# A four-layer graph network on one core: third edge stage sums equal source rows per pair of tiles instead of per group of four

### Which function is being tuned?

```python
def _L2_gnn_ref(h, edge_index, edge_attr, eW1, eb1, eW2, eb2, nW1, nb1, nW2, nb2):
    row, col = (edge_index[0], edge_index[1])          # src, dst
    e_in = jnp.concatenate([h[row], h[col], edge_attr], axis=1)
    m = jax.nn.silu(e_in @ eW1 + eb1)
    m = jax.nn.silu(m @ eW2 + eb2)
    agg = jax.ops.segment_sum(m, row, num_segments=h.shape[0])
    n_in = jnp.concatenate([h, agg], axis=1)
    out = jax.nn.silu(n_in @ nW1 + nb1) @ nW2 + nb2
    return out
# ...
h = jnp.maximum(_layernorm(x, axis=-1), 0.0)
x = x + _L2_gnn_ref(h, edge_index, edge_weight1, ...)
```

### What does the change do?

In the third edge stage the equality matrix and the sums cover tiles 0 and 1 and tiles 2 and 3 apart: six blocks in place of ten. An edge is then "first" within its pair of tiles. The target rows for that (`pair_row`) are computed in the first edge stage beside `src_row`: for tiles 2 and 3 two comparisons against the keys of tile 2, and of tiles 2 and 3, give the rank within the pair. As the two pairs of a group may now both add to one row, GpSimd issues the scatters of a pair only after those of the pair ahead have landed, and the order is: gathers of tiles 0 and 1, scatters of tiles 0 and 1 of group g - 4, gathers of tiles 2 and 3, scatters of tiles 2 and 3. Two buffers of the second edge stage share their space to make room.

```diff
--- before.py
+++ after.py
@@ -241,6 +241,7 @@
         g.src = keep("src_key", [P, ET])
         g.dst = keep("dst_key", [P, ET])
         g.src_row = keep("src_row", [P, ET])
+        g.pair_row = keep("pair_row", [P, ET])
         g.spare = keep("spare", [P, J])
         g.ef = a["edge_attr_16"]
         g.src_index = keep("src_index", [P, ET], I32)
@@ -715,7 +716,7 @@
     return b if s.ring == RING else (RING * i + b) % s.ring
 
 
-def pool_edges(pool, s, g_, layer, used, lead=4, extra=0, held=()):
+def pool_edges(pool, s, g_, layer, used, lead=4, extra=0, held=(), by_pairs=False):
 
 
 
@@ -739,18 +740,29 @@
                                         bass.IndirectOffsetOnAxis(ap=index[:, grp * J + j:grp * J + j + 1], axis=0)
                                         ).then_inc(s.gathered[grp % s.ring], 16)
 
-    def scatter(grp):
-        if grp >= 1:
-            pool.wait_ge(s.scattered, grp * (16 * J))
+    def scatter(grp, lo=0, hi=J):
+        if grp >= 1 or lo > 0:
+            pool.wait_ge(s.scattered, 16 * (grp * J + lo))
         else:
             all_zeroed(pool, g_, layer)
-        pool.wait_ge(s.to_ready, grp + 1)
-        pool.wait_ge(s.total_ready, grp + 1)
+        if lo == 0:
+            pool.wait_ge(s.to_ready, grp + 1)
+            pool.wait_ge(s.total_ready, grp + 1)
         settle()
         at = grp % s.totals
-        for j in range(J):
+        for j in range(lo, hi):
             pool.indirect_dma_start(table[:, :], bass.IndirectOffsetOnAxis(ap=s.to[:, at, j:j + 1], axis=0),
                                     s.total[:, at, j, :], None, compute_op=ALU.add).then_inc(s.scattered, 16)
+
+    if by_pairs:
+        for grp in range(EDGE_GROUPS + lead):
+            for lo in (0, 2):
+                if grp < EDGE_GROUPS:
+                    gather(grp, lo, lo + 2)
+                if grp >= lead:
+                    scatter(grp - lead, lo, lo + 2)
+        pool.wait_ge(s.scattered, 16 * J * EDGE_GROUPS)
+        return
 
     scattered = 0
     for grp in range(EDGE_GROUPS):
@@ -814,7 +826,7 @@
     return t[:, at:at + (j + 1) * P]
 
 
-def first_rows_in_steps(dve, s, g_, across, w, chain, keep=None, into=None):
+def first_rows_in_steps(dve, s, g_, across, w, chain, keep=None, into=None, keep_pairs=None):
 
 
 
@@ -835,9 +847,19 @@
             if j == J - 1:
                 chain.done(ins)
             yield
+        if keep_pairs is not None:
+            for k, n in ((2, 1), (3, 2)):
+                ins = dve.scalar_tensor_tensor(out=w.pair_junk[:, (k - 2) * P:(k - 2 + n) * P],
+                                               in0=across[:, 0, 2 * P:(2 + n) * P], scalar=s.key[:, b % 2, k:k + 1],
+                                               in1=g_.before[:, GROUP - n * P:GROUP], op0=ALU.is_equal, op1=ALU.mult,
+                                               accum_out=w.pair_rank[:, k - 2:k - 1])
+            chain.done(ins)
         chain.done(dve.tensor_tensor(w.first[:, :], s.key[:, b % 2, :], g_.spare[:, :], ALU.subtract))
         yield
         chain.wait(dve, grp)
+        if keep_pairs is not None:
+            chain.done(dve.scalar_tensor_tensor(out=w.pair_first[:, :], in0=w.pair_rank[:, :], scalar=1.5,
+                                                in1=w.first[:, 2:4], op0=ALU.is_lt, op1=ALU.mult))
         chain.done(dve.scalar_tensor_tensor(out=w.row[:, :], in0=w.rank[:, :], scalar=1.5, in1=w.first[:, :],
                                             op0=ALU.is_lt, op1=ALU.mult))
         yield
@@ -845,6 +867,9 @@
         chain.done(dve.tensor_tensor(w.row[:, :], w.row[:, :], g_.spare[:, :], ALU.add))
         yield
         chain.wait(dve, grp)
+        if keep_pairs is not None:
+            dve.tensor_scalar(keep_pairs[:, grp * J:grp * J + 2], w.row[:, 0:2], 0.0, None, ALU.add)
+            dve.tensor_tensor(keep_pairs[:, grp * J + 2:grp * J + 4], w.pair_first[:, :], g_.spare[:, 2:4], ALU.add)
         if keep is not None:
             dve.tensor_scalar(keep[:, bass.ds(grp * J, J)], w.row[:, :], 0.0, None, ALU.add)
 
@@ -855,8 +880,8 @@
     return of_group
 
 
-def first_rows(dve, s, g_, across, w, chain, keep=None):
-    return whole(first_rows_in_steps(dve, s, g_, across, w, chain, keep))
+def first_rows(dve, s, g_, across, w, chain, keep, keep_pairs):
+    return whole(first_rows_in_steps(dve, s, g_, across, w, chain, keep, None, keep_pairs))
 
 
 def whole(work):
@@ -868,22 +893,27 @@
 
 
 ROW_STEPS = 5
+PAIR_STEPS = 2
 
 
 def row_space(sb, junk=True):
     q = Parts()
-    q.junk = sb("junk", [P, BLOCKS]) if junk else None
+    if junk:
+        q.junk = sb("junk", [P, BLOCKS])
+        q.pair_junk = sb("pair_junk", [P, 3 * P])
+        q.pair_rank = sb("pair_rank", [P, 2])
+        q.pair_first = sb("pair_first", [P, 2])
     q.rank = sb("rank", [P, J])
     q.first = sb("first", [P, J])
     q.row = sb("row", [P, J])
     return q
 
 
-def known_rows(dve, s, g_):
+def known_rows(dve, s, rows):
 
     def of_group(i, b):
         total_free(dve, s, i, b)
-        dve.tensor_scalar(s.to[:, total_slot(s, i, b), :], g_.src_row[:, bass.ds((RING * i + b) * J, J)], 0.0, None,
+        dve.tensor_scalar(s.to[:, total_slot(s, i, b), :], rows[:, bass.ds((RING * i + b) * J, J)], 0.0, None,
                           ALU.add).then_inc(s.to_ready, 1)
     return of_group
 
@@ -918,6 +948,24 @@
         for k in range(j, J):
             ins = pe.matmul(to(j), pairs(s.equal[:, b % 2, :], k)[:, j * P:(j + 1) * P], messages(k),
                             start=(k == j), stop=(k == J - 1))
+    return ins
+
+
+def pair_block(t, j, k, count=1):
+
+    at = (k // 2 * 3 + k % 2 + j % 2) * P
+    return t[:, at:at + count * P]
+
+
+def sums_over_pairs(pe, s, b, to, messages):
+
+
+
+    for j in range(J):
+        last = j // 2 * 2 + 1
+        for k in range(j, last + 1):
+            ins = pe.matmul(to(j), pair_block(s.equal[:, b % 2, :], j, k), messages(k), start=(k == j),
+                            stop=(k == last))
     return ins
 
 
@@ -986,7 +1034,7 @@
 
             @block.vector
             def _(dve):
-                norm_chain, row_chain = Chain(norm_steps, NORM_STEPS), Chain(row_steps, ROW_STEPS)
+                norm_chain, row_chain = Chain(norm_steps, NORM_STEPS), Chain(row_steps, ROW_STEPS + PAIR_STEPS)
                 score_chain = Chain(score_steps, 1)
                 dve.memset(msg[:, :, :, D:D + 1], 1.0).then_inc(ones_set, 1)
 
@@ -1032,7 +1080,7 @@
 
                 in_turn(EDGE_GROUPS, [
                     (3, stage_key(dve, s, g.src)), (2, moment), (3, add_scores),
-                    (3, first_rows(dve, s, g, across, r, row_chain, keep=g.src_row)), (3, clip),
+                    (3, first_rows(dve, s, g, across, r, row_chain, g.src_row, g.pair_row)), (3, clip),
                     (3, select(dve, s, across, alpha, alpha_ready))], RING)
                 rest_of_constants(dve, g, q, p_rest[:, 0, :], p_rest[:, 1, :])
 
@@ -1148,7 +1196,8 @@
 
         x_rows = sb("x_rows", [P, RING, J, D])
         feat = sb("feat", [P, RING, J * 16])
-        featT = sb("featT", [17, GROUP])
+        feat_space = sb("featT", [P, GROUP])
+        featT = feat_space[0:17, :]
         added = sb("added", [P, J, D])
         msg = sb("msg", [P, 2, J, D])
         w = norm_space(sb, J)
@@ -1176,7 +1225,7 @@
         base = s.rows[0][:, :, :, 0:D]
         guard = sb("guard", [P, NR, J])
         inv = sb("inv", [P, NR, J])
-        stats = sb("row_stats", [P, NR, J, 6])
+        stats = feat_space[:, 0:NR * J * 6].rearrange("p (g j k) -> p g j k", j=J, k=6)
         spot = sb("row_spot", [P, 1])[0:1, 0:1]
         diff = sb("mean_diff", [P, QUAD * J])
         both = sb("mean_sum", [P, NR // QUAD, QUAD * J])
@@ -1772,7 +1821,7 @@
 
             @block.gpsimd
             def _(pool):
-                pool_edges(pool, s, g, 2, used=(h_turned,), held=AHEAD)
+                pool_edges(pool, s, g, 2, used=(h_turned,), held=AHEAD, by_pairs=True)
 
             @block.vector
             def _(dve):
@@ -1785,9 +1834,11 @@
                     dve.wait_ge(spread_out[b], 32 * (i + 1))
                     if beyond(i, b, 2):
                         dve.wait_ge(s.summed, grp - 1)
-                    for j in range(J):
-                        ins = dve.tensor_scalar(pairs(s.equal[:, b % 2, :], j), across[:, b, 0:(j + 1) * P],
-                                                s.key[:, b % 2, j:j + 1], None, ALU.is_equal)
+                    for k in range(J):
+                        lo = k // 2 * 2
+                        ins = dve.tensor_scalar(pair_block(s.equal[:, b % 2, :], lo, k, k + 1 - lo),
+                                                across[:, b, lo * P:(k + 1) * P], s.key[:, b % 2, k:k + 1], None,
+                                                ALU.is_equal)
                     ins.then_inc(s.equal_ready, 1)
 
                 def moment(i, b):
@@ -1826,7 +1877,7 @@
 
                 in_turn(EDGE_GROUPS, [
```

(6 more changed lines are left out.)

### Where does the old version spend its time?

One profiled execution on the slowest core, in us unless ns is written; L12 is line 12 of the kernel. 1 busy time (PEld: TensorE's weight loads), 2 busy tenths in 40 slices (PEclk: granted clock), 3 DMA queues, 4 the chain that ended last, 5 costly groups with the idle time before them and its releaser, 6 DMA issues. The chain is left out here.

```text
span 4149.6 us, 67857 instructions
## 1 busy us (share of the span) xinstructions
PE 3063.0 (74%) x17579; PEld 2506.9 (60%) x17579; DVE 2876.3 (69%) x12398; ACT 2171.1 (52%) x4662; POOL 2726.6 (66%) x2270
## 2 busy tenths in 40 slices
PE   1553344337776888869999999799996788874899
PEld 1543333326665555546666666589996677764798
DVE  3876666459998999965555555466664788865577
ACT  1332222215555888865455455366664555542798
POOL 6777777867777555775666667524344788887443
PEclk8666666657777999989999999999998788886899
DMA  8444444467777888755666666577874333333786
GB/s 334 94 92 92 92 91 92 75 155 216 214 221 188 224 227 227 250 167 121 145 153 147 149 149 154 110 237 244 245 245 150 46 43 43 43 42 32 244 273 231
DMA packets 440750, 653.05 MB, mean 157 GB/s; under 512 B 75786, under 2 KB 229534, under 8 KB 439288
## 3 DMA queue, kind: packets, MB, share of 16 engines
q1 hardware_dynamic: 282344, 468.85, 34.7%
q0 software_dynamic: 156800, 154.58, 25.0%
q10 hardware_dynamic: 1296, 26.16, 1.5%
HBM read 364.71 MB, written 284.62 MB: 156 GB/s over the span
## 5 line engine op out<-in xcount | busy, mean ns | idle before, releaser
L752 POOL DMA_INDIRECT sums<-edges_total,edges_scatter_to x588 | 931.5, 1584 | 343.0 <-issue 181.3
L738 POOL DMA_INDIRECT edges_rows<-sums,src_index x588 | 575.2, 978 | 208.1 <-issue 174.4
L919 PE MATMUL edges_p_tail<-edges_msg,edges_equal 128*128 128x256 f32 (+1 forms) x1960 | 381.2, 357 | 79.1 <-DVE edges_equal L901 40.9
L919 PEld LDWEIGHTS edges_p_tail<-edges_msg,edges_equal 128*128 128x128 f32 x1960 | 341.5, 220 | 158.2 <-issue 72.7
L752 POOL DMA_INDIRECT sums<-held_rows,edges_scatter_to x196 | 326.7, 1667 | 165.8 <-DMA sums<-held_rows,edges_scatter_to 98.3
L155 DVE BATCH_NORM_STATS2 edges_stats<-edges_rows 128x6 f32<-128x128 f32 x852 | 190.1, 281 | 332.4 <-DMA edges_rows<-in_x,dst_index 256.2
L1047 PE MATMUL edges_p_turned<-ident,edges_rows 128*128 128x128 f32 x196 | 53.8, 428 | 481.7 <-ACT edges_rows L205 481.7
L2243 POOL DMA_INDIRECT dst_rows_ahead<-sums,dst_index x196 | 185.3, 946 | 323.1 <-SPq L2228 272.7
L205 ACT ACTIVATE edges_rows<-edges_rows,edges_shift,edges_rstd 128x128 f32<-128x128 f32 x852 | 341.8, 480 | 93.3 <-DMA x_src<-edges_rows 59.0
L1047 PEld LDWEIGHTS edges_p_turned<-ident,edges_rows 128*128 128x128 f32 x196 | 34.3, 212 | 491.0 <-ACT edges_rows L205 491.0
L1808 DVE SCALAR_TENSOR_TENSOR edges_m<-edges_weights_across,eW1w,edges_p_first 128x512 f32<-128x512 f32 x98 | 73.2, 747 | 263.4 <-PE edges_p_first L1852 263.4
(11 more groups left out here) (308 smaller groups left out, 8899.8 us busy)
## 6 DMA issues: line engine op xcount, KB each, us to landing
sums<-zeros SPq DMA_DIRECT2D x192, 264.0 KB
nodes_x<-sums SPq DMA_DIRECT2D x196, 256.0 KB, 3.3
nodes_t<-sums SPq DMA_DIRECT2D x98, 512.0 KB, 3.7
sums<-late_first_zeros ACTq DMA_DIRECT2D x9, 2838.0 KB, 36.3
sums<-zeros SPq DMA_DIRECT2D x192, 133.0 KB
sums<-zeros SPq DMA_DIRECT2D x192, 132.0 KB
edges_t<-sums SPq DMA_DIRECT2D x98, 258.0 KB, 4.5
nodes_t<-sums SPq DMA_DIRECT2D x98, 258.0 KB, 2.9
```

The costliest lines, as they stand in the source:

```text
L738: pool.indirect_dma_start(rows[:, grp % s.ring, j, :], None, of[:, :], bass.IndirectOffsetOnAxis(ap=index[:, grp * J + j:grp * J + j + 1], ...
L752: pool.indirect_dma_start(table[:, :], bass.IndirectOffsetOnAxis(ap=s.to[:, at, j:j + 1], axis=0), s.total[:, at, j, :], None, compute_op= ...
L919: ins = pe.matmul(to(j), pairs(s.equal[:, b % 2, :], k)[:, j * P:(j + 1) * P], messages(k), start=(k == j), stop=(k == J - 1))
```

### What were the times without the change?

| | |
|---|---|
| median of 3 runs | 4163.96 us (4155.33 to 4168.69) |
| profiled execution, its own time | 4151.35 us |
| span of the profile | 4149.6 us |
| first edge stage, 90 to 870 us | GpSimd busy 616.14 us with 522 instructions, VectorE 502.24, TensorE 331.31 |
| third edge stage, 2200 to 2400 us | TensorE busy 190.66 us, GpSimd 135.26, VectorE 115.47, ScalarE 99.21; DMA share 0.67, 150 GB/s |
| granted TensorE clock there | 1.00 |
| first and last of the sums of that stage | L919 from 1885.6 us; the last copy ahead of them at 2675.0 us |

### What was predicted before the run?

TensorE was taken to bound the third edge stage at 16.5 us a group, with GpSimd taking over at 15.1; -59 - 6 + 5 = -60 us gave 4104 us, and the prediction was 4102 us, range 4078 to 4142.

### Did it help?

New time over old: 1.0109, so slower.

| | before | changed |
|---|---|---|
| median | 4162.99 us (4 runs) | 4211.34 us (4 runs) |
| ratio | | 1.0109 (95% interval 1.0085 to 1.0132) |
| profiled span | 4149.6 us | 4211.3 us |
| third edge stage: first to last copy of messages by ScalarE | 1884.9 to 2675.0 = 790.1 us | 1903.6 to 2729.4 = 825.8 us |
| last scatter of the stage, after the last such copy | 2688.24 - 2675.0 = 13.2 us | 2746.23 - 2729.4 = 16.8 us |

The kernel became about 1.1% slower. Most of the loss stands in the stage that the change was about: 35.7 us, and 3.6 more behind it.

A forecast was written before the change was run, and what follows sets the result against it.

The forecast's parts named there:

- TensorE's gain is 1.8 us per group: Third edge stage: six products in place of ten drop 8 of 20 records, 1.8 us, giving a TensorE period of about 14.75 us.
- GpSimd takes over the pace once pairs wait for each other: Third edge stage: GpSimd's mean group rises from 13.9 to 15.1 us with waits; against 16.5 before, 59 us saved over 42 groups.
- A landing takes 3.7 us in the mean, so a group with four gathers waits 1.6 us: GpSimd, third edge stage: two gathers between pairs cover 2.9 us, so a light group waits twice, 1.6 us in all.
- The strongest way to the other side: GpSimd's scatters: 5 us mean landings, 2.1 us wait a pair, period 17.0 us, about 4180 us; slower overall given 0.05.
- The groups after the last gather save 6 us: End of the third edge stage: groups behind the last gather were to save another 6 us.
- one more wait at the end costs 3 us: End of the third edge stage: the last pair of scatters waits once more, adding 3 us.
- The additions to the first edge stage cost some 2 us: First edge stage: two comparisons and three small VectorE operations per group, with GpSimd the limit, add some 2 us at its end.

### Why was the prediction wrong?

A faster kernel was forecast (4102 us), and a slower one was measured: 4211.34 us against 4162.99, a ratio of 1.0109 (1.0085 to 1.0132). The main cause is a wait that the change brings in: the second pair of a group's four scatters must wait until the first pair has landed. With sums, order of instructions and bytes kept and the second pair sent to another table, so that it need not wait, the kernel took 4107.46 us.

- *TensorE's gain is 1.8 us per group.* Right. The sums fell from 4.55 to 2.83 us, and without the wait a group takes 14.81 us (14.75 forecast). That gain is there only while TensorE sets the pace.
- *GpSimd takes over the pace once pairs wait for each other.* Right. The group's period became GpSimd's: 17.47 us in the changed kernel, and 17.53 with the old sums of ten products and the new order and wait alone (4206.32 us). Those two agree although TensorE has 1.8 us less to do in one of them: the saving bought nothing.
- *A landing takes 3.7 us in the mean, so a group with four gathers waits 1.6 us.* This is the step that failed. The landing was not one number. As GpSimd sees it, the second pair's takes 3.1 us or less and the first pair's about 7.1, and the two gathers behind each pair cover 2.9 of that. Such a group has 7.14 + 3.09 us of gaps where 2.9 + 2.9 us were needed anyway: 4.4 us of new wait, a cost of 12.6 + 4.4 = 17.0 us. With one group of eight gathers and 17.7 us in four, the mean is 17.2; 17.5 was measured and 15.1 forecast. Over the stage that is 790.1 to 825.8 us in place of a gain.
- *Why 7 us.* The 3.7 us were estimated from landings in other surroundings: a quiet stretch (3.15 us) and the second edge stage (5.03 us). What sets the landing is in the queue of SyncE, which the prediction did not look at: zeros, issued when a group has landed, and keys, weights and node rows behind them, 1.56 MB per group, start to leave at 2201.0 us, and the first pair at 2201.9. Both wait for the same event, the landing of the second pair ahead. With the zeros and most node loads taken from the groups, 1.04 MB of the 1.56, the gap ahead of the second pair fell from 7.14 to 3.11 us, a group took 14.80 us, and the stage's copies 726.7 us, with the wait still in the kernel. At the stage's end, beside 1.04 MB of zeros and node rows, the landing took 4.0 to 4.2 us. In groups with eight gathers these transfers started to leave 3.2 us ahead of the first pair and four gathers (5.4 us) hid nearly all of the landing. In the kernel before, the same traffic left ahead of the four scatters (zeros 5.8 us or more, the rest 0.9 or more), the last of them had landed 2.3 us after its end, and the next group's scatters came about eight microseconds or more after it. The Trainium skill, page "DMA: Bandwidth & Descriptors", section "Queues, rings and completion order", says that each DMA engine takes turns between the queues that have work for it; a scatter that shares the engines with a burst would by that land later, and the 7.14 against 3.11 us agree.
- *The strongest way to the other side: landings of 5 us, a period of 17.0 us, 4180 us.* This was the case that came, by the right mechanism: the two landings were 7.1 and at most 3.1 us, and a group's new wait 4.4 us where this case had 4.2. It was given too little weight. Its time was too low because a group took 17.47 us, because the last groups got slower, and because the first stage cost more than 2 us.
- *The groups after the last gather save 6 us; one more wait at the end costs 3 us.* The first is wrong: with no gathers between them every pair waits 3 to 4.2 us, and the last five groups' scatters took 65.0 us where they had taken 59.7, the wait at the end included. The second is right: 13.2 us became 16.8 between the last copy and the last scatter.
- *The additions to the first edge stage cost some 2 us.* Too low. With them and the shared space alone the kernel took 1.0025 times as long (1.0011 to 1.0039), about 10 us, and its median was 16.7 us higher; the shared space alone gave 0.9986 (0.9977 to 0.9996). The last scatter of the first stage comes only some 4 us later, the rest appears in the second stage, ahead of GpSimd's 128 gathers that the third stage must wait for. Which of the added operations, or which tile's new place, does it is not shown.

The parts add up roughly: 36 us in the stage, 4 at its end and 10 to 17 from the additions to the first stage make 50 to 57; 48 were measured between the medians, 62 between the two profiled executions. Without the wait the change would be worth 53 us.

That an indirect DMA shows 1.6 us in the profile says nothing about when it has landed. The Trainium skill, page "Perfetto Trace Analysis", section "DMA Instruction — SWDGE (GPSIMD)", says that the reported end is the end of writing descriptors and not of moving data; here a 1.59 us scatter ended at 2205.39 us, and the one that waited for its landing started at 2212.92, so the trace agrees.

### What carries over to other kernels?

A wait that a change brings in is priced by the event that it waits for in the very place where it will stand, not by that event elsewhere; before trusting an average, look at what else is released by the same semaphore, in the queues of all issuing engines. A saving on the engine that sets the pace is worth no more than the slack of the next one (here 16.5 us against a mean of 13.9), and what the change adds to that next engine comes off first. Where ordered scatters must follow each other, put work between them for as long as the slowest landing, or keep bulk DMAs out of that time.

### What did the runs show that was not expected?

- Landing of 2 x 128 rows of 1 KB with accumulation, as the waiting GpSimd sees it: 3.1 us or less with no bulk DMA issued beside it, 7.1 us beside 1.56 MB of ordinary DMAs, 4.0 to 4.2 beside 1.04 MB, and 3.1 us or less again beside 0.5 MB.
- The queue of SyncE, which waits for the same landing, went on 2.2 us after the last scatter's end in the mean over 32 groups of the changed kernel (2.1 to 2.4).
- An in-order queue that has nothing to do with the data (zeros for another table) sets the length of a wait here, since it is released by the same landing as the scatters are.
- TensorE's granted clock in the stage fell from 1.00 to 0.95 with its pauses, and was 1.00 again where the waits were gone (2200 to 2400 us, no wait for the first pair). It follows the loss and does not make it: with the old sums and the new wait it was 0.97, at the same time per group.
